# A wait ahead of TensorE's last branch, in a state-space block with an MLP on eight cores

## What was changed

TensorE waits for the first increment of `mlp_gated`, which VectorE gives with the gate product of chunk 0, before it comes to the branch that `place_carried` emits. Nothing else differs.

```diff
@@ -1828,6 +1828,7 @@
                     if g == HG - 1 and c == 0:
                         ins.then_inc(first_rows_psum, 1)
                 ins.then_inc(mlp_psum, 1)
+            pe.wait_ge(mlp_gated, 1)
             place_carried(pe, "pe", carried)
```

## The computation

```python
# x: (1, 2048, 512) f32; mod = silu(c) @ wmod gives six vectors sa, ca, ga, sb, cb, gb
h = _layernorm(x, axis=-1) * (1 + ca) + sa
x = x + ga * _L0_attn_ref(h, W_in, W_out, gamma, beta, D)
#   zxbca = h @ W_in.T; decay = exp(-exp(a_log)); 32 heads of 64 x 64
#   states = states * decay + x_t (outer) b_t;  y_t = states . c_t + x_t * D
#   y = y * silu(z); layer norm over 2048; y @ W_out.T
h = _layernorm(x, axis=-1) * (1 + cb) + sb
h1 = gelu(h @ proj1.T + proj1_bias)            # 512 -> 2048
x = x + gb * (h1 @ proj2.T + proj2_bias)       # 2048 -> 512
```

## Where the time went without the edit

| | |
|---|---|
| time before, median of 3 | 272.31 us (272.18 to 272.75) |
| profiled execution | 272.04 us |
| its span, slowest core (core 0) | 270.3 us; cores 267.0 to 270.3 us |
| TensorE busy on core 0 | 259.9 us, 96% |
| VectorE, ScalarE, GpSimd busy | 202.3, 151.3, 174.2 us |
| mean granted TensorE clock, core 0 | 0.984 of full speed |

### One profiled run, no edit

The page is one execution under the profiler, slowest core; times in us unless marked ns, Lnnn a source line. Parts: engine busy times, 40 slices in busy tenths (PEclk is TensorE's granted clock), DMA queues, the critical chain, the costliest instruction groups (busy, mean ns, idle before and its releaser), DMA issues.

```text
span 270.3 us, 6157 instructions; the slowest of 8 cores (267.0 to 270.3 us)
## 1 busy us (share of the span) xinstructions
PE 259.9 (96%) x2104; PEld 234.5 (87%) x2104; DVE 202.3 (75%) x427; ACT 151.3 (56%) x328; POOL 174.2 (64%) x159
## 2 busy tenths in 40 slices
PE   6999999999999999999999999999999989999990
PEld 6787999899899899999989989989974979898880
DVE  5862378699599789969967889899876656775733
ACT  4444573847637655854934764655481566765620
POOL 7064496987985995896695598599555075354230
PEclk9998999999999999999999999999997999999998
DMA  6998559448448727508907624924410219655002
GB/s 154 247 343 287 135 158 209 169 152 164 155 153 227 244 78 236 196 19 225 344 39 206 187 78 144 203 87 122 139 52 3 76 28 307 184 189 152 2 4 84
DMA packets 15252, 41.75 MB, mean 154 GB/s; under 512 B 1840, under 2 KB 6128, under 8 KB 12912
## 3 DMA queue, kind: packets, MB, share of 16 engines
q1 hardware_dynamic: 15216, 41.30, 52.5%
HBM read 40.74 MB, written 0.56 MB: 153 GB/s over the span
## 4 chain that ended last, share of the span: by engine, by line
PE 88%; DVE 6%; issue 2%; ACT 2%; DMA 1%; DVEq 0%; ACTq 0%
PE bank L1355 17%; PE bank L1356 16%; PE bank L1357 16%; PE bank L1570 3%; PE bank L1821 3%; PE bank L1823 3%; PE bank L1826 3%; PE bank L1592 3%; PE bank L1644 3%; PE bank L1637 2%; PE bank L1638 2%; PE bank L1603 2%; PE bank L1582 2%; PE bank L1362 2%; DVE cc L995 1%
## 5 line engine op out<-in xcount | busy, mean ns | idle before, releaser
L543 POOL TENSOR_TENSOR w_lo<-w_raw,w_hi 128x512 fp32r<-128x512 f32 x84 | 120.7, 1452 | 46.6 <-ACT w_hi L638 36.1
L1355 PE MATMUL bank<-hT_hi,w_hi 128*128 128x256 f32 x308 | 89.6, 291 | 0.1
L1356 PE MATMUL bank<-hT_lo,w_hi 128*128 128x256 f32 x308 | 87.1, 283 | 0.0
L1357 PE MATMUL bank<-hT_hi,w_lo 128*128 128x256 f32 x308 | 87.0, 283 | 0.0
L1355 PEld LDWEIGHTS bank<-hT_hi,w_hi 128*128 128x128 f32 x308 | 58.9, 191 | 3.4 <-issue 1.4
L638 ACT CAST w_hi<-w_raw 128x512 fp32r<-128x512 f32 x96 | 58.6, 620 | 2.1 <-PE bank L1826 1.3
L1356 PEld LDWEIGHTS bank<-hT_lo,w_hi 128*128 128x128 f32 x308 | 58.9, 191 | 0.6
L1357 PEld LDWEIGHTS bank<-hT_hi,w_lo 128*128 128x128 f32 x308 | 58.8, 191 | 0.0
L1089 DVE SCALAR_TENSOR_TENSOR wb_sum<-o_raw,col,wb_sum 128x512 f32<-128x512 f32 x16 | 26.4, 1649 | 0.0
L569 POOL TENSOR_TENSOR yy_sum<-yy_sum,y_sq 128x256 f32<-128x256 f32 x15 | 15.0, 1001 | 10.3 <-ACT y_sq L749 10.3
L959 DVE TENSOR_TENSOR w_lo<-w_raw,w_hi 128x512 fp32r<-128x512 f32 x12 | 14.5, 1205 | 8.1 <-ACT w_hi L638 8.1
(11 more groups left out here) (219 smaller groups left out, 547.2 us busy)
## 6 DMA issues: line engine op xcount, KB each, us to landing
w_raw<-w_blocks_dram SPq DMA_DIRECT2D x14, 1024.0 KB, 7.1
w_raw<-w_blocks_dram SPq DMA_DIRECT2D x16, 512.0 KB, 4.8
o_raw<-w_out_dram SPq DMA_DIRECT2D x16, 256.0 KB, 7.4
w_mod_sb<-w_mod_dram SPq DMA_DIRECT2D x4, 1024.0 KB, 11.2
w_mod_sb<-w_mod_first_dram SPq DMA_DIRECT2D x8, 256.0 KB, 7.3
w_raw<-w_blocks_dram SPq DMA_DIRECT2D x8, 256.0 KB, 9.4
e_hT<-cum_rows_scratch SPq DMA_DIRECT2D x16, 128.0 KB, 7.0
cum_b<-cum_rows_scratch SPq DMA_DIRECT2D x14, 128.0 KB, 7.6
```

The costliest lines, as they stand in the source:

```text
L543: nc.gpsimd.tensor_tensor(w_lo[m % 2][:, part], w_raw[m % 2][:, part], w_hi[m % 2][:, part].bitcast(F32), ALU.subtract).then_inc(wlo_pool, 1)
L1355: nc.tensor.matmul(bank, lhsT=hi_l, rhs=hi_r, start=start, stop=False)
L1356: nc.tensor.matmul(bank, lhsT=hi_l, rhs=lo_r, start=False, stop=False)
L1357: return nc.tensor.matmul(bank, lhsT=lo_l, rhs=hi_r, start=False, stop=stop)
```

## Timing with the edit

Run time went down by 0.55%.

| | before | with the wait |
|---|---|---|
| median of the runs | 272.39 us | 271.04 us |
| ratio, 95% interval | | 0.9945 (0.9927 to 0.9964) |
| profiled execution | 272.04 us | 271.01 us |
| its span, slowest core | 270.3 us (core 0) | 269.2 us (core 4) |
| TensorE busy on that core | 259.9 us | 258.7 us |

The kernel became 0.55% faster, about 1.5 us. Ratios and means over executions leave out those in which a die ran longer at a lower granted clock, so the ratio is not quite that of the two medians.

The account below looks back on a forecast made before the run. The output tail was taken to bound the kernel: VectorE gates and adds, SyncE stores and their landing. The change added 0 on that path, 272.3 + 0.0 = 272.3 us, range 271.6 to 273.0 us.

Parts of the forecast that it names:

- TensorE's own work and its part in the closing barrier give nothing: At the closing barrier: SyncE's 0.2 us wait for TensorE is not lengthened, TensorE arriving some four microseconds ahead.
- If the sequencer runs ahead, the branch moves by 0.4 to 0.9 us: At TensorE's last branch: delay of about 0.4 to 0.9 us, or 0.03 us if it waited for the last product.
- The path that sets the end changes by 0: Output tail: one wait added, nothing removed, SyncE's 3.2 us landing wait kept; sum 0, within 0.2% given 0.70.
- A later fetch would, if anything, run into the stores: Output tail: the 16 KB fetch near 263.65 us, 0.4 to 0.9 us later, may meet the first store.
- The collision: Last store: late fetch holds its DMA engine, about 0.8 us at the end, 273.1 us; slower by over 0.2%, chance 0.16.
- A smaller chance of faster, by 0.7 us: Around the fetch near 263.65 us: moving it could give back about 0.7 us, 271.6 us; faster by over 0.2%, chance 0.14.

## Review

### Why the prediction of no change was wrong

**The cause of the 1.5 us.** TensorE's last branch jumps over its out-of-line path. In the kernel before it starts 1.2 us before VectorE's gate product of chunk 0 ends, since TensorE's sequencer runs ahead of its queue, takes 3.5 to 3.8 us, and goes with two code fetches of 16 KB, one 1.0 us behind its start and one 0.9 us behind its end, means of the cores. Before the change the second began 3.1 to 3.6 us after the gate product, while the last output store was on its way. It occupied one DMA engine for 1.0 to 1.7 us, and the last 1 KB pieces of the store, eight on seven cores and sixteen on one, left only after it: on every core the first of them starts within 0.02 us of the fetch's end. The last landing came at 5.90 us. With the branch held back 1.27 us the second fetch began at 4.2 us or later, the pieces were already out, and the last landing came at 4.43 us. With TensorE's path and branch left out it came at 4.06 us.

The start of the second fetch decides, core by core. Over the kernel before, the changed one and one whose branch was held only for TensorE's last product of chunk 0, 24 cores, times from the end of the gate product of chunk 0:

| second fetch starts, us after the gate | cores | last store lands |
|---|---|---|
| 3.09 to 3.60 | 9 | 5.48 to 6.37 us |
| 3.69 to 4.83 | 15 | 4.05 to 4.74 us |

With the branch held until the stores had landed, so that neither fetch falls among them, the last 1 KB piece starts at 3.62 to 3.66 us. That is where the two groups part. In the nine cases with the early fetch the landing follows the end of the fetch by 1.0 to 1.5 us.

The Trainium skill, "Runtime: NRT & Kernel Launch", section "Instruction fetch mechanics", says that code comes in 16 KiB blocks over the sequencer's own DMA queue and that a taken branch outside the loaded window makes execution wait for a fetch. The trace agrees with the block for TensorE, 16,384 bytes each (the fetches of another queue, q14, are mostly 8,192 bytes), and with the wait: 3.5 to 3.8 us for this branch against 0.09 us for the one in the middle that is not taken. The Trainium skill, "DMA: Bandwidth & Descriptors", section "Queues, rings and completion order", says that a DMA engine turns between its queues at packet boundaries. That fits the pieces that started within 0.02 us of the end of a 16 KB packet; the records do not name the engine, so that it is the same one is inferred from the times.

**Point by point.**

- *TensorE's own work and its part in the closing barrier give nothing, since it arrives some four microseconds ahead.* The first half is right: SyncE waits 0.2 us for TensorE there before and after, and the steps from gate to add to the first store's issue did not move. The margin was wrong, because the branch's own 3.4 to 4.0 us were left out: in the changed kernel it ends 0.7 to 0.9 us ahead of the last landing.
- *If the sequencer runs ahead, the branch moves by 0.4 to 0.9 us.* The mechanism was right, the size too small: it moved from 1.23 us before the end of the gate product to 0.04 us after it, 1.27 us, because four matmuls had yet to start when it began.
- *The path that sets the end changes by 0.* This is the step that failed. The stores' landing was taken as a fixed 3.2 us wait. It held 1.8 us of a wait for a code fetch: undisturbed the landing comes at 4.1 us after the gate product, and it came at 5.9 us; SyncE's wait for it is 1.4 to 1.5 us where no fetch of TensorE falls among the stores. The profile before had two signs of it: the landing wait itself, 3.2 us on the slowest core for a store of 128 KB, and a single 16 KB fetch at 267.2 us in the middle of that store. The DMA traffic of 265.0 to 267.9 us on that core has it in one line:

```profile
q8 instruction: 1, 0.02, 3.6%
```

- *A later fetch would, if anything, run into the stores.* The right kind of event and the wrong fetch. I weighed only the fetch before the stores. It was read as landing near 263.65 us; it starts there and lasts 1.35 us, to 265.0 us, when the store traffic begins. Moving that one did cost: in the changed kernel the third store's issue came at 2.48 us instead of 2.21, on seven of the eight cores 0.4 us behind the end of this fetch, and the landing at 4.43 instead of the undisturbed 4.06 to 4.10 us. But the fetch behind it was already colliding, and the same delay freed it. The collision had been priced at 0.8 us, from no row; it measured 1.8 us.
- *A smaller chance of faster, by 0.7 us, if the first fetch hinders something.* The direction was met, but 0.7 us is half of what was measured, and it was another fetch that hindered. That the direction was among the cases is luck.

**The gain is one of timing, not of waiting.** All times here are again from the end of the gate product, the tail being the time from there to the end of the span; the kernel before took 272.55 us beside these variants. Held for TensorE's last product of chunk 0 (branch 0.69 us before that end) the kernel took 271.93 us: in its profile seven cores ended at 4.4 to 4.6 us and one at 6.02 us, and the slowest core sets the time. Held for all three gate products (branch at 1.50 us) the first fetch fell into the stores, the tail was 5.74 us and the time 271.95 us; there the branch itself ends level with the landing, so the collision is not shown to be its only limit. The intervals of these two times overlap that of the changed kernel; it is the tails that part them, 4.83 us on the mean and 5.13 us at most in the changed kernel. Held until the stores had landed, the landing wait was 1.4 us but the branch's 3.3 to 3.9 us came at the end, 273.67 us. With the path and branch left out the tail was 4.45 us, the shortest of all; that kernel took 275.68 us because its earlier stages were 3.8 us slower, for a reason left open.

### What to carry to other kernels

Read the traffic behind the last stores column by column: here the single pieces behind a gap had been held up, and the code fetch that ended with the gap named the cause. A branch near the end over a block of code can bring code fetches, here 1.0 and 4.5 us behind its start, so place it by where these fall and by where the branch itself ends, and check every core, since a few tenths of a microsecond decide. A landing wait that is longer than the same store takes undisturbed is not a constant of the sum.

### What the runs showed of the hardware that was not expected

- A taken branch of TensorE over its out-of-line path took 3.3 to 4.1 us in all five profiles that have it, 40 cores, with one 16 KB fetch 0.9 to 1.7 us after its start (median 1.0) and another 0.7 to 1.3 us after its end (median 0.8). A branch not taken took 0.09 us.
- One 16 KB code fetch takes 0.9 to 1.7 us of a DMA engine and delayed the last landing of a 128 KB store by 1.4 to 2.3 us (5.48 to 6.37 us after the gate product against 4.04 to 4.11 us without TensorE's branch). The held pieces start within 0.02 us of the fetch's end on all nine cores.
- A fetch of TensorE's code can go with a later issue of a store: in the changed kernel the third store's issue starts 0.37 to 0.41 us after the end of the first fetch on seven cores, 2.36 to 2.84 us after the gate product instead of the 2.21 us of every other profile. On the eighth, where the fetch came 0.5 us later, it starts on time and takes 0.8 us instead of 0.4 us.
- The sequencer of TensorE reached the branch 0.8 us ahead of the start of its last matmul (262.78 and 263.59 us on core 0).
